# Splitting the next layer's weights: from GpSimd to ScalarE and VectorE, inside the feed-forward chunks

## The chip, the cores and the metric

The kernel runs on one core of one Trainium2 chip. The metric is the device time of one execution in microseconds (us). A core has five engines with a queue of their own each: TensorE (matrix products; PE in the profile, PEld its weight loads), VectorE (DVE), ScalarE (ACT), GpSimd (POOL) and SyncE (SP, which here only issues DMA transfers). The queues run in order and meet at semaphores. A matrix product reads SBUF and writes PSUM, from which VectorE and ScalarE take it.

## The reference, cut to what matters

A macaron block: a six-layer local transformer at half weight, a causal attention over all tokens, and the six-layer transformer again. `x` is 2 x 1024 tokens of 128 numbers, in float32.

```python
for i in range(DEPTH):                                   # DEPTH = 6
    x = attn_layer(shift_tokens(x), Wqkv[i], q_scale[i], k_scale[i], Wo[i]) + x
    x = ffn_layer(shift_tokens(x), ln_g[i], ln_b[i], W1[i], b1[i], W2[i], b2[i]) + x
...
x = x + 0.5 * _L0_ffn_ref(_layernorm(x, axis=-1), ...)   # the loop above
x = x + _L0_attn_ref(_layernorm(x, axis=-1), ...)        # causal attention, 16 heads
x = x + 0.5 * _L0_ffn_ref(_layernorm(x, axis=-1), ...)   # the loop again, same weights
```

`attn_layer` makes q, k and v with one product by `Wqkv` (128 x 3072), normalises q and k per head, scales and rotates them, and attends within windows of 32. `ffn_layer` is a layer norm, a gated product pair with gelu (hidden width 341) and a product back.

## The kernel before

`window_half` (line 236) is one six-layer half and is called twice; `global_attention` lies between. Tokens are worked through in 16 units of 128 tokens (`UNITS`) per layer for attention, and in four chunks of 512 for the feed-forward part. Each engine has its own `layer` function with its order written out by hand; the layers run in a hardware loop `Fori(0, DEPTH - 1)` of five passes, each with `more_layers` true, and a last layer outside it. Between two layers there is thus a boundary at which the next layer's weights are needed, five times in each half.

The float32 product with `Wqkv` is made in three passes of a faster type (`three_passes`, line 453): high part times low part, low times high, high times high. So each layer's weights need a high part `wqkv_hi` (`round_weights`, line 310: three casts of 128x1024) and a low part `wqkv_lo` (`rest_of_weights`, line 316: six subtractions of 128x512), and the rotary tables have to be multiplied with the layer's scales (`tables`, line 324: four products of 128x512). At a boundary all three are GpSimd's, at the end of its loop pass (lines 926 to 931). In the preamble of a half (the block of lines 337 to 371) the casts are ScalarE's, the subtractions GpSimd's and the tables VectorE's; VectorE first makes the norm of all tokens (`normalise`), TensorE turns them and ScalarE copies them out (lines 370, 371).

SyncE issues the loads of weights and scales (`load_projections`, lines 305 and 306) after the last unit's `diagonal` transfers (lines 416, 418), since the weights' buffer lies over the attention's work buffers.

At the end of a layer the last attention units and the chunks are interwoven. In each chunk c: TensorE's `mean(c)` (line 605), VectorE's `centre(c)` (1046), ScalarE's `squares_of(c)` (825), TensorE's `variance(c)` (613), VectorE's `deviation(c)` (a chain `rsqrt` of small steps, lines 155 to 161, each of which waits for the one before, and four products at 1054), TensorE's `spread(c)` (620), VectorE's `normal(c)` (1059, 1061), and for the three pieces j TensorE's `up(c, j)` (636, 637), ScalarE's `gelu(c, j)` (831), VectorE's `hidden(c, j)` (1068) and TensorE's `down(c, j)` (644); `result(c)` (1076) ends it. `residual` (1010, 1012) adds an attention unit's output to `Y`, and `mean(c)` of a later chunk waits for it. In chunk 2 TensorE begins the next layer (`open_first`, lines 686 to 693), for which it waits for `w_split`, the semaphore of the low parts.

GpSimd's own steady work is `rest` (line 887, `xs_lo`, 128x128), `keep` and the rotary products of the attention units (913, 917).

Of the kernel before, what the change touches and what calls it, by code (L numbers as in the profile page):

```python
# [7 lines left out]
P = 128  # L8
NT = T // P
DEPTH, HEADS, DH, WIN = 6, 16, 64, 32  # L10
# [16 lines left out]
def macaron_program(nc, x_in, wqkv_in, wo_in, w1_in, w2_in, vec_in, scale_in, ma_down_in, ma_heads_in,  # L27
# [4 lines left out]
    with ctx:  # L32
# [20 lines left out]
        def bank(b, n=1):  # L53
# [40 lines left out]
        counted = {  # L94
            "tensor": [qk_ready, v_ready, t_ready, s_ready, o_ready, wo_ready, mu_ready, var_ready,
                       rb_ready, w1_ready, w2_ready],
            "scalar": [xs_ready, sq_ready, v_out, t_out, p_ready, pt_ready, pt_sent, o_out, fsq_ready, gel_ready],
            "vector": [qn_ready, cos_ready, s_taken, block_ready, y_ready, norm_step, soft_step,
                       xc_ready, diag_ready, xn_ready, hid_ready, x_ready, var_step, aff_step],
            "gpsimd": [lo_ready, w_hi, w_split, sin_ready, k_cos_ready, turn_ready, k_kept],  # L100
        }

        def done(unit, per=1, part=0):

            return unit * per + part + 1 + CREDIT
# [23 lines left out]
        def plain(eng):  # L129

            eng.sem_inc(passed_sp if eng is nc.sync else passed_pool, 1)
# [104 lines left out]
        def window_half(half, scope):  # L236
# [70 lines left out]

            def round_weights(copy, layer):  # L310
                for n in range(3):
                    cols = slice(INNER * n, INNER * n + INNER)
                    last = copy(wqkv_hi[:, cols], wqkv[:, cols])
                last.then_inc(w_hi, 1)

            def rest_of_weights(g, layer):
                g.wait_ge(w_hi, done(layer))
                plain(g)
                for n in range(6):
                    cols = slice(CHUNK * n, CHUNK * n + CHUNK)  # L320
                    last = g.tensor_tensor(wqkv_lo[:, cols], wqkv[:, cols], wqkv_hi[:, cols], ALU.subtract)
                last.then_inc(w_split, 1)

            def tables(eng, layer):

                eng.wait_ge(cos_ready, done(layer * UNITS - 1))
                eng.wait_ge(k_cos_ready, done(layer * UNITS - 1))
                eng.wait_ge(sin_ready, done(layer * UNITS - 1, 2, 1))
                for n in range(0, NT, 2):
                    last = eng.tensor_tensor(turn[:, n:n + 2].rearrange("p t a e -> p t (a e)"),  # L330
                                             rotary[:, n:n + 2].rearrange("p t a e -> p t (a e)"),
                                             scales.unsqueeze(1).broadcast_to([P, 2, 4 * DH]), ALU.mult)
                last.then_inc(turn_ready, 1)
                eng.wait_ge(turn_ready, done(layer))


            with nc.Block() as block:
                @block.gpsimd
                def _(g):
                    for t in kT + v_last + V + [pT, pT_last]:  # L340
                        last = g.memset(t, 0.0)
                    last.then_inc(set_up, 1)
                    rest_of_weights(g, L0)

                @block.sync
                def _(sp):
                    sp.dma_start(rotary[:], rotary_in).then_inc(w_rot, 16)
                    load_projections(sp, 0)

                @block.vector  # L350
                def _(v):
                    v.memset(X[64:128, :, 0:1], 0.0)
                    v.memset(Y[64:128, :, 0:1], 0.0)
                    normalise(v, ln_x, ln_q)
                    v.wait_ge(w_rot, 16 * (half + 1))
                    v.wait_ge(w_attn, (L0 + 1) * 32)
                    tables(v, L0)

                @block.tensor
                def _(pe):  # L360
                    turn_tokens(pe, 2 * half, ln_x)

                @block.scalar
                def _(a):
                    a.wait_ge(w_attn, (L0 + 1) * 32)
                    round_weights(a.copy, L0)
                    for j in range(4):
                        a.wait_ge(ln_T, 8 * half + j + 1)
                        b, c = j // 2, CHUNK * (j % 2)
                        a.copy(X[0:64, b, c:c + CHUNK], bank(j)[0:64, :])  # L370
                        a.copy(X[64:128, b, c + 1:c + 1 + CHUNK], bank(j)[64:128, :])
# [19 lines left out]
            with nc.Block() as block:  # L391
# [326 lines left out]
                def _(a):  # L718
# [22 lines left out]
                    def layer(l, more_layers):  # L741
# [85 lines left out]
                        def gelu(c, j):  # L827
                            C, m = C0 + c, FP[j]
                            a.wait_ge(w1_ready, done(C, NF, j))
                            a.wait_ge(hid_ready, done(C, NF, j - 2))  # L830
                            a.activation(gel[j % 2][0:m, :], bank(up_bank(c, j) + 1)[0:m, :], ACT.Gelu,
                                         bias=vec[0:m, NF + j:NF + j + 1]).then_inc(gel_ready, 1)
# [11 lines left out]
                        products(last - 1)  # L844
                        gelu(0, 1)
                        diagonal(last)
                        gelu(0, 2)

                        squares_of(2)
# [27 lines left out]

                @block.gpsimd
                def _(g):
                    def layer(l):  # L880
                        U0 = (l + L0) * UNITS

                        def rest(U, k):

                            g.wait_ge(xs_ready, done(U))
                            plain(g)
                            g.tensor_tensor(xs_lo[:, k % 2, :], xs[:, k % 2, :], xs_hi[:, k % 2, :],
                                            ALU.subtract).then_inc(lo_ready, 1)

                        def keep(U, k):  # L890

                            g.wait_ge(s_ready, done(U - 2))
                            b = kT[k % 2]
                            plain(g)
                            g.tensor_copy(b[:, :, :, 0:WIN], b[:, :, :, P:P + WIN]).then_inc(k_kept, 1)

                        def step(i, k, has):
                            U = U0 + 4 * i + k
                            if has(1):
                                keep(U - 1, k - 1)  # L900
                            if has(-1):
                                rest(U + 1, k + 1)
                            if has(0):
                                t = 2 * i + k // 2
                                hd = DH // 2
                                for q in range(2):
                                    g.wait_ge(qn_ready, done(U, 2, q))
                                    g.wait_ge(t_ready, done(U - 1, 4, 2 * q + 1))
                                    plain(g)
                                    for r in range(2):  # L910
                                        tab = turn[:, bass.ds(t, 1), 2 + q, hd * r:hd * r + hd].broadcast_to(
                                            [P, HEADS, hd])
                                        last = g.tensor_tensor(by_sin[:, q, :, hd * r:hd * r + hd],  # L913
                                                               qn[:, q, :, hd * (1 - r):hd * (2 - r)], tab, ALU.mult)
                                    last.then_inc(sin_ready, 1)
                                tab = turn[:, bass.ds(t, 1), 1, :].broadcast_to([P, HEADS, DH])
                                g.tensor_tensor(by_cos[:, 1], qn[:, 1], tab, ALU.mult).then_inc(k_cos_ready, 1)  # L917

                        rest(U0, 0)
                        attention(g, step)  # L920
                        keep(U0 + UNITS - 1, UNITS - 1)

                    with g.Fori(0, DEPTH - 1) as l:
                        layer(l)

                        g.wait_ge(v_ready, done((l + L0) * UNITS + UNITS - 1))
                        g.wait_ge(w_attn, (l + L0 + 2) * 32)
                        plain(g)
                        round_weights(g.tensor_copy, l + L0 + 1)
                        rest_of_weights(g, l + L0 + 1)  # L930
                        tables(g, l + L0 + 1)
                    layer(DEPTH - 1)


                @block.vector
                def _(v):
# [31 lines left out]
                    def layer(l, more_layers):  # L968
# [135 lines left out]
                        hidden(1, 0)  # L1104
                        deviation(2)
                        hidden(1, 1)
                        hidden(1, 2)
                        normal(2)
                        residual(W0 + 3, 3, 3)
# [1 line left out]

                        centre(3)
                        hidden(2, 0)
                        deviation(3)
                        hidden(2, 1)
                        hidden(2, 2)
                        normal(3)
                        result(2)
# [619 lines left out]
```

## Time and profile before

| | |
|---|---|
| three runs | 4581.92, 4590.59 and 4597.36 us, median 4590.59 |
| profiled execution | 4582.56 us, its span 4580.8 us |
| granted TensorE clock, mean over the span | 0.957 |
| TensorE (PE) busy | 4004.9 us, 87% |
| TensorE's weight loads (PEld) busy | 3095.6 us, 68% |
| VectorE (DVE) busy | 3724.4 us, 81% |
| ScalarE (ACT) busy | 2587.9 us, 56% |
| GpSimd (POOL) busy | 2040.4 us, 45% |

These shares are averages over all stages. The timeline, on which the rows further down rest, lists an engine's instructions in order of time: start in us from the span's start, duration in us, engine, line of the kernel, operation, what it writes and reads, shape, and how many alike were put together; a bracket gives the idle time of the engine just ahead of it and who ended it. SPq is SyncE's queue.

### The profile page before, as it was taken

How to read it: one execution, taken by the hardware profiler on the slowest of the kernel's cores; microseconds unless marked ns; L12 is line 12 of the kernel's file. 1: busy time of each engine (PE TensorE's matmuls, PEld its weight loads, DVE VectorE, ACT ScalarE, POOL GpSimd, SP SyncE). 2: the span in 40 equal slices, each digit the busy share in tenths (PEclk: the TensorE clock that was granted, in tenths of full speed). 3: DMA queues.
4: the chain of work that ended last, by engine and by line, in shares of the span. 5: the costliest groups of instructions: out<-in, count | busy, mean ns of one | idle time of the engine just before them, and what ended most of it. 6: DMA issues, size and time to landing. Idle time of an engine off the chain costs nothing. (4 is left out here: it accounts for less than half of the span.)

```text
span 4580.8 us, 113416 instructions
## 1 busy us (share of the span) xinstructions
PE 4004.9 (87%) x42352; PEld 3095.6 (68%) x42352; DVE 3724.4 (81%) x7539; ACT 2587.9 (56%) x4124; POOL 2040.4 (45%) x1530
## 2 busy tenths in 40 slices
PE   5988989989989989948858779889899899898998
PEld 4866857858858768615536558678588587586785
DVE  7988979979979989745325289899799799898996
ACT  4755746737747647512413457467477476475674
POOL 5644536535536455320010056355365354464561
PEclk9999999999999999977978989999999999999999
DMA  2111111111111111140030011111111111111111
GB/s 60 27 39 23 27 35 29 27 36 26 28 34 28 40 23 27 19 98 1 2 83 2 14 38 26 37 27 28 38 25 27 36 26 35 30 26 41 24 27 23
DMA packets 436340, 142.17 MB, mean 31 GB/s; under 512 B 413008, under 2 KB 419152, under 8 KB 433872
## 3 DMA queue, kind: packets, MB, share of 16 engines
q1 hardware_dynamic: 434608, 131.33, 13.2%
q8 instruction: 359, 5.88, 0.5%
q10 hardware_dynamic: 1152, 3.15, 0.3%
q14 instruction: 221, 1.81, 0.1%
HBM read 38.72 MB, written 1.05 MB: 9 GB/s over the span
## 5 line engine op out<-in xcount | busy, mean ns | idle before, releaser
L913 POOL TENSOR_TENSOR pool<-pool 128x512 f32<-128x512 f32 x768 | 1170.5, 1554 | 1169.4 <-DVE pool L957 1169.2
L528 PE MATMUL psum<-squares,pool 128*128 128x128 f32 x3072 | 702.1, 276 | 62.2 <-ACT pool L751 26.7
L530 PE MATMUL psum<-squares,pool 128*128 128x128 f32 x3072 | 696.3, 274 | 0.0
L738 ACT ACTIVATE pool<-psum 128x1024 f32<-128x1024 f32 x384 | 394.2, 1026 | 384.2 <-PE psum L457 384.2
L562 PE MATMUL psum<-pool 128*64 128x128 f32 x6144 | 543.3, 291 | 21.3 <-DMA pool<-pool 19.3
L758 ACT COPY pool<-psum 64x512 f32<-64x512 f32 x768 | 447.7, 583 | 176.8 <-PE psum L530 171.1
L455 PE MATMUL psum<-wqkv_hi,xs_lo 128*128 128x512 f32 x1152 | 524.5, 455 | 23.7 <-DVE pool L957 16.2
L528 PEld LDWEIGHTS psum<-squares,pool 128*128 128x128 f32 x3072 | 431.3, 140 | 125.1 <-ACT pool L785 48.6
L941 DVE TENSOR_REDUCE pool<-pool 128x16 f32<-128x1024 f32 x384 | 453.0, 1212 | 48.3 <-ACT pool L738 42.2
L917 POOL TENSOR_TENSOR pool<-pool 128x1024 f32<-128x1024 f32 x192 | 458.4, 2388 | 0.0
L456 PE MATMUL psum<-wqkv_lo,xs_hi 128*128 128x512 f32 x1152 | 457.2, 397 | 0.0
L457 PE MATMUL psum<-wqkv_hi,xs_hi 128*128 128x512 f32 x1152 | 456.3, 396 | 0.0
L957 DVE TENSOR_TENSOR pool<-psum,pool 128x1024 f32<-128x1024 f32 x384 | 445.9, 1200 | 3.7 <-DVE pool L161 2.9
L502 PE MATMUL psum<-pool 128*128 128x128 f32 x3072 | 390.8, 279 | 61.8 <-ACT pool L758 58.3
L530 PEld LDWEIGHTS psum<-squares,pool 128*128 128x128 f32 x3072 | 432.8, 141 | 15.7 <-issue 0.2
L502 PEld LDWEIGHTS psum<-pool 128*128 128x128 f32 x3072 | 359.3, 191 | 111.1 <-ACT pool L758 93.5
L563 PE MATMUL psum<-pool 128*64 128x32 f32 x6144 | 422.0, 206 | 0.0
L563 PEld LDWEIGHTS psum<-pool 128*64 128x64 f32 x6144 | 420.1, 136 | 0.0
L562 PEld LDWEIGHTS psum<-pool 128*64 128x64 f32 x6144 | 340.7, 137 | 97.1 <-issue 62.3
L966 DVE TENSOR_TENSOR pool<-pool 128x1024 f32<-128x1024 f32 x192 | 393.4, 2049 | 7.8
L547 PEld LDWEIGHTS psum<-pool 128*32 128x32 f32 x12288 | 326.8, 109 | 87.0 <-issue 77.9
L547 PE MATMUL psum<-pool 128*32 128x128 f32 x12288 | 381.9, 274 | 1.3
(168 smaller groups left out, 7749.5 us busy)
## 6 DMA issues: line engine op xcount, KB each, us to landing
pool<-pool SPq DMA_DIRECT2D x768, 64.0 KB, 2.5
pool<-pool SPq DMA_DIRECT2D x192, 128.0 KB, 2.4
pool<-in_wqkv SPq DMA_DIRECT2D x12, 1536.0 KB, 6.1
k_st<-turn_st SPq DMA_DIRECT2D x8, 1536.0 KB, 21.7
pool<-in_wo SPq DMA_DIRECT2D x12, 512.0 KB, 3.3
pool<-in_w SPq DMA_DIRECT2D x12, 341.0 KB, 3.0
pool<-in_w SPq DMA_DIRECT2D x12, 192.0 KB, 2.9
rotary<-in_rotary SPq DMA_DIRECT2D x2, 1024.0 KB, 4.9
```

The source lines that it names most:

```text
L455: pe.matmul(o, xs_lo[:, k % 2, :], wqkv_hi[:, c], start=True, stop=False)
L456: pe.matmul(o, xs_hi[:, k % 2, :], wqkv_lo[:, c], start=False, stop=False)
L457: return pe.matmul(o, xs_hi[:, k % 2, :], wqkv_hi[:, c], start=False, stop=True)
L502: last = pe.matmul(bank(7)[:, 0:P], wo[:, c, :], oT[:, c, :], start=(c == 0), stop=(c == PAIRS - 1))
L528: pe.matmul(o, by_cos[:, p // 2, 2 * c:2 * c + 2, :], ident, start=True, stop=False, is_transpose=True)
L530: last = pe.matmul(o, by_sin[:, p // 2, 2 * c:2 * c + 2, :], ident, start=False, stop=True, is_transpose=True)
L547: last = pe.matmul(o, qT[:, c, WIN * w:WIN * w + WIN], kT[k % 2][:, c, :, WIN * w:WIN * w + 2 * WIN], start=False, stop=(c % 4 == 3))
L562: pe.matmul(o, V[k % 4][:, DH * h:DH * h + DH], pT[:, h, :], start=True, stop=False)
L563: last = pe.matmul(o[:, 0:WIN], v_last[k % 2][:, DH * h:DH * h + DH], pT_last[:, h, :], start=False, stop=True)
L913: last = g.tensor_tensor(by_sin[:, q, :, hd * r:hd * r + hd], qn[:, q, :, hd * (1 - r):hd * (2 - r)], tab, ALU.mult)
L917: g.tensor_tensor(by_cos[:, 1], qn[:, 1], tab, ALU.mult).then_inc(k_cos_ready, 1)
L941: last = v.tensor_reduce(ss[:, HEADS * q:HEADS * (q + 1)], sq[:, INNER * q:INNER * (q + 1)].rearrange("p (h e) -> p h e", e=DH), AX.X, ALU ...
```

## The change

Every layer's split and tables leave GpSimd. ScalarE makes the high parts, at a boundary in feed-forward chunk 0, between `diagonal(last)` and `gelu(0, 2)`, behind a wait for the loads. VectorE makes all six low parts in chunk 1, between `hidden(1, 1)` and `hidden(1, 2)`, and the tables in chunk 2, two products ahead of `deviation(3)` and two ahead of `hidden(2, 2)`. In the preambles the low parts go from GpSimd to VectorE, behind the norm and ahead of the tables. The semaphores `w_hi`, `w_split` and `turn_ready` change hands with them.

```diff
-            "gpsimd": [lo_ready, w_hi, w_split, sin_ready, k_cos_ready, turn_ready, k_kept],
+            "gpsimd": [lo_ready, sin_ready, k_cos_ready, k_kept],
...
-            def round_weights(copy, layer):
+            def round_weights(a):
                 for n in range(3):
                     cols = slice(INNER * n, INNER * n + INNER)
-                    last = copy(wqkv_hi[:, cols], wqkv[:, cols])
+                    last = a.copy(wqkv_hi[:, cols], wqkv[:, cols])
                 last.then_inc(w_hi, 1)
 
-            def rest_of_weights(g, layer):
-                g.wait_ge(w_hi, done(layer))
-                plain(g)
-                for n in range(6):
+            def rest_of_weights(v, layer, pieces):
+
+                v.wait_ge(w_hi, done(layer))
+                for n in pieces:
                     cols = slice(CHUNK * n, CHUNK * n + CHUNK)
-                    last = g.tensor_tensor(wqkv_lo[:, cols], wqkv[:, cols], wqkv_hi[:, cols], ALU.subtract)
-                last.then_inc(w_split, 1)
...
+                    last = v.tensor_tensor(wqkv_lo[:, cols], wqkv[:, cols], wqkv_hi[:, cols], ALU.subtract)
+                if 5 in pieces:
+                    last.then_inc(w_split, 1)
+
+            def tables(v, layer, pieces):
+
+                v.wait_ge(cos_ready, done(layer * UNITS - 1))
+                v.wait_ge(k_cos_ready, done(layer * UNITS - 1))
+                v.wait_ge(sin_ready, done(layer * UNITS - 1, 2, 1))
+                for n in pieces:
+                    last = v.tensor_tensor(turn[:, 2 * n:2 * n + 2].rearrange("p t a e -> p t (a e)"),
+                                           rotary[:, 2 * n:2 * n + 2].rearrange("p t a e -> p t (a e)"),
+                                           scales.unsqueeze(1).broadcast_to([P, 2, 4 * DH]), ALU.mult)
+                if 3 in pieces:
+                    last.then_inc(turn_ready, 1)
...
-                    rest_of_weights(g, L0)
...
-                    tables(v, L0)
+                    rest_of_weights(v, L0, range(6))
+                    tables(v, L0, range(4))
...
                         diagonal(last)
+                        if more_layers:
+                            a.wait_ge(v_ready, done(last))
+                            a.wait_ge(w_attn, (l + L0 + 2) * 32)
+                            round_weights(a)
                         gelu(0, 2)
...
-                        g.wait_ge(v_ready, done((l + L0) * UNITS + UNITS - 1))
-                        g.wait_ge(w_attn, (l + L0 + 2) * 32)
-                        plain(g)
-                        round_weights(g.tensor_copy, l + L0 + 1)
-                        rest_of_weights(g, l + L0 + 1)
-                        tables(g, l + L0 + 1)
-                    layer(DEPTH - 1)
+                    layers(g, layer)
...
                         hidden(1, 1)
+                        if more_layers:
+                            rest_of_weights(v, l + 1 + L0, range(6))
                         hidden(1, 2)
...
                         hidden(2, 0)
+                        if more_layers:
+                            tables(v, l + 1 + L0, (0, 1))
                         deviation(3)
                         hidden(2, 1)
+                        if more_layers:
+                            tables(v, l + 1 + L0, (2, 3))
                         hidden(2, 2)
```

## Rows read from the trace of the kernel before

**Rows 1.** Timeline of SyncE's queue (SPq) at the first layer boundary.
```profile
313.56 0.33 SPq L306 DMA_DIRECT2D pool<-in_scale  x1
```

**Rows 2.** Timeline of GpSimd at the first boundary.
```profile
320.19 3.01 POOL L313 CAST wqkv_hi<-pool 128x1024 fp32r<-128x1024 f32 x3 [28.57 <-DMA pool<-in_scale]
323.38 6.33 POOL L321 TENSOR_TENSOR wqkv_lo<-pool,wqkv_hi 128x512 fp32r<-128x512 f32 x6 [0.18 <-POOL wqkv_hi L313]
329.68 4.94 POOL L330 TENSOR_TENSOR pool<-rotary,pool 128x512 f32<-128x512 f32 x4
335.21 0.41 POOL L887 TENSOR_TENSOR xs_lo<-pool,xs_hi 128x128 fp32r<-128x128 f32 x1 [0.59 <-POOL pool L330]
```

**Rows 3.** Timeline of VectorE, first boundary, chunk 1's deviation and what follows.
```profile
328.02 0.16 DVE L155 TENSOR_SCALAR pool<-psum 128x4 f32<-128x4 f32 x1 [3.85 <-PE psum L613]
...
329.77 1.20 DVE L160 TENSOR_TENSOR pool<-pool 128x4 f32<-128x4 f32 x1
...
335.27 0.37 DVE L161 SCALAR_TENSOR_TENSOR pool<-pool 128x4 f32<-128x4 f32 x1
335.67 0.88 DVE L1054 TENSOR_SCALAR pool<-squares,pool 128x128 f32<-128x128 f32 x4
...
338.71 0.69 DVE L1059 TENSOR_TENSOR pool<-pool,psum 128x512 f32<-128x512 f32 x1 [0.85 <-PE psum L620]
...
340.19 0.30 DVE L1012 TENSOR_TENSOR Y<-psum,X 64x128 f32<-64x128 f32 x1
```

**Rows 4.** The same in chunk 2: deviation(3), and hidden(2,2).
```profile
347.06 0.16 DVE L155 TENSOR_SCALAR pool<-psum 128x4 f32<-128x4 f32 x1 [0.62 <-PE psum L613]
...
349.32 0.87 DVE L1054 TENSOR_SCALAR pool<-squares,pool 128x128 f32<-128x128 f32 x4
...
353.61 0.75 DVE L1068 SCALAR_TENSOR_TENSOR pool<-psum,pool 85x512 f32<-85x512 f32 x1 [2.76 <-ACT pool L831]
```

**Rows 5.** Timeline of TensorE, first boundary: down(0), mean(2), spread(2), mean(3).
```profile
317.13 2.74 PE L644 MATMUL psum<-pool 128*128 128x512 f32 x6
319.71 1.02 PE L605 MATMUL psum<-Y,mean_w 128*128 128x512 f32 x2
...
336.60 2.07 PE L620 MATMUL psum<-pool,ones 128*128 128x512 f32 x2 [4.18 <-DVE pool L1054]
...
341.88 1.25 PE L605 MATMUL psum<-Y,mean_w 128*128 128x512 f32 x2
```

**Rows 6.** A stretch of 2 us: length, busy PE PEld DVE ACT POOL; PEclk, DMA, GB/s.
```profile
336.00:338.00 2.00, 1.40 (x2) 0.83 (x3) 1.86 (x5) 0.00 (x0) 0.00 (x0) 0.50 0.00 0
```

**Rows 7.** Timeline of ScalarE, first boundary, chunk 0: last diagonal copy, gelu(0,2).
```profile
313.57 0.63 ACT L773 COPY pool<-pool 32x512 f32<-32x512 f32 x1
315.55 0.68 ACT L831 ACTIVATE pool<-psum,pool 85x512 f32<-85x512 f32 x1 [1.34 <-PE psum L637]
```

**Rows 8.** The cast's line 313, ScalarE's part: ns min/median/max, first and last start.
```profile
L313 ACT CAST wqkv_hi<-pool x6: 1039/1040/1045, 19.0 to 2640.1; 128x1024 fp32r<-128x1024 f32 x6
```

**Rows 9.** Timeline of VectorE, first boundary, chunk 0: hidden(0,2) and the residual.
```profile
316.26 0.75 DVE L1068 SCALAR_TENSOR_TENSOR pool<-psum,pool 85x512 f32<-85x512 f32 x1 [2.99 <-ACT pool L831]
...
318.39 0.29 DVE L1012 TENSOR_TENSOR Y<-psum,X 64x128 f32<-64x128 f32 x1
```

**Rows 10.** Timeline of VectorE in the first half's preamble: norm chain, tables.
```profile
22.36 0.95 DVE L159 TENSOR_TENSOR ln_s<-ln_s 128x16 f32<-128x16 f32 x1
...
27.53 1.01 DVE L161 SCALAR_TENSOR_TENSOR ln_s<-ln_s 128x16 f32<-128x16 f32 x1
...
31.42 2.50 DVE L330 TENSOR_TENSOR pool<-rotary,pool 128x512 f32<-128x512 f32 x4
```

**Rows 11.** Timeline of VectorE at the last boundary: the residual ahead of mean(3).
```profile
4234.21 0.30 DVE L1012 TENSOR_TENSOR Y<-psum,X 64x128 f32<-64x128 f32 x1
```

**Rows 12.** Timeline of TensorE at the last boundary: mean(3).
```profile
4234.73 1.02 PE L605 MATMUL psum<-Y,mean_w 128*128 128x512 f32 x2
```

**Rows 13.** Timeline of ScalarE in the first half's preamble: the last copy.
```profile
36.86 0.58 ACT L371 COPY X<-psum 64x512 f32<-64x512 f32 x1
```

More of the change, by code:

```diff
@@ L96, in macaron_program @@
                        rb_ready, w1_ready, w2_ready],
-            "scalar": [xs_ready, sq_ready, v_out, t_out, p_ready, pt_ready, pt_sent, o_out, fsq_ready, gel_ready],
+            "scalar": [xs_ready, sq_ready, v_out, t_out, p_ready, pt_ready, pt_sent, o_out, fsq_ready, gel_ready, w_hi],
             "vector": [qn_ready, cos_ready, s_taken, block_ready, y_ready, norm_step, soft_step,
-                       xc_ready, diag_ready, xn_ready, hid_ready, x_ready, var_step, aff_step],
-            "gpsimd": [lo_ready, w_hi, w_split, sin_ready, k_cos_ready, turn_ready, k_kept],
+                       xc_ready, diag_ready, xn_ready, hid_ready, x_ready, var_step, aff_step, w_split, turn_ready],
+            "gpsimd": [lo_ready, sin_ready, k_cos_ready, k_kept],
         }
@@ L320, in rest_of_weights @@
                     cols = slice(CHUNK * n, CHUNK * n + CHUNK)
-                    last = g.tensor_tensor(wqkv_lo[:, cols], wqkv[:, cols], wqkv_hi[:, cols], ALU.subtract)
-                last.then_inc(w_split, 1)
[L324 to L334, printed above, removed]
+                    last = v.tensor_tensor(wqkv_lo[:, cols], wqkv[:, cols], wqkv_hi[:, cols], ALU.subtract)
@@ L365, in _ @@
                     a.wait_ge(w_attn, (L0 + 1) * 32)
-                    round_weights(a.copy, L0)
+                    round_weights(a)
                     for j in range(4):
@@ L846, in layer @@
                         diagonal(last)
+                        if more_layers:
+                            a.wait_ge(v_ready, done(last))
+                            a.wait_ge(w_attn, (l + L0 + 2) * 32)
+                            round_weights(a)
                         gelu(0, 2)
@@ L879, in _, with layer @@
                 def _(g):
-                    def layer(l):
+                    def layer(l, more_layers):
                         U0 = (l + L0) * UNITS
@@ L921, in layer @@
                         keep(U0 + UNITS - 1, UNITS - 1)
-                    with g.Fori(0, DEPTH - 1) as l:
-                        layer(l)
-                        g.wait_ge(v_ready, done((l + L0) * UNITS + UNITS - 1))
-                        g.wait_ge(w_attn, (l + L0 + 2) * 32)
-                        plain(g)
-                        round_weights(g.tensor_copy, l + L0 + 1)
-                        rest_of_weights(g, l + L0 + 1)
-                        tables(g, l + L0 + 1)
-                    layer(DEPTH - 1)
+                    layers(g, layer)
                 @block.vector
```

## Prediction

> **What bounds the kernel now.** TensorE is busiest over the whole span, but the change touches only the passage from one layer to the next, so I read the share of busy time once and then only that passage: ten boundaries (five in each half), and the two preambles. I walked the first boundary, 310 to 356 us, engine by engine in the timeline. The reader is to see there who is late at each step, not who is busy.
>
> The loads of the next layer's weights are issued by SyncE at 313 us, behind the transfers of the last unit's diagonal blocks [rows 1]. GpSimd waits for them until 320.19, and then works in one row: high parts, low parts, tables, 14.4 us in all [rows 2]. Nobody asks for its results before TensorE's first product of the next layer, which is queued behind mean(3) at 341.88 [rows 5], so none of GpSimd's own time is on the path. What costs is beside it. In chunk 1's deviation VectorE has a chain of small steps, each waiting for the one before. In its middle one step takes 1.20 us, though it handles 128x4 elements [rows 3], and the steps are that long just as long as GpSimd's two-input operations run (each of its four tables lasts a quarter of 4.94 us [rows 2]). Chunk 3's chain, with GpSimd idle, takes the ordinary 0.2 us a step [rows 4]. TensorE stands still for 4.18 us behind the slow chain, and then starts at half speed: the granted clock is 0.50 there, 1.2 of 2.4 GHz, and a pair of records that takes 1.02 us at mean(2) takes 2.07 at spread(2) [rows 5, 6].
>
> **Part 1: high parts to ScalarE in chunk 0 (the new wait).** ScalarE ends the last diagonal copy at 313.57 + 0.63 = 314.20 and runs gelu(0,2) at 315.55 [rows 7]. The change puts the wait for the loads between the two. GpSimd's row says when they have landed: 320.19 [rows 2]. Nothing in the change issues them sooner, since SyncE's order is untouched and what it waited for was the diagonal's transfers. So ScalarE stands for 6.0 us, then casts: 1040 ns for 128x1024, three times, from ScalarE's own casts in the preamble [rows 8]; with the 3.01 us that the trio took on GpSimd the end is 323.2. gelu(0,2) is 7.65 us late. Queued behind it on ScalarE are squares_of(2) and all of chunk 1. On VectorE hidden(0,2), which stood at 316.26, comes at 323.9, and behind it in order are normal(1), the residual and result(0). They have no slack but the 1.0 us between the residual's end, 318.39 + 0.30 [rows 9], and TensorE's mean(2) at 319.71 [rows 5]. Cost: 7.65 - 1.0 = 6.65 us.
>
> TensorE can do two of chunk 0's three down products (2.74 us for the three [rows 5]) and is then idle from 318.9 to 324.7. That is 5.8 us, longer than the 4.18 us after which the clock was found at 0.50 [rows 5, 6]. A pair of matmul records of 128x512 takes 0.86 us at the full clock (mean(2) at 319.71 to the next at 320.57) and about twice that at half. The mean and the first pairs of up(1,0) then lie on the path. If two pairs are slow the price is 1.7 us, if none 0, if four 3.4; the slow stretch of before lasted from 336.60 to about 342 [rows 5], some 5 us, of which the last down product and a wait would take nearly 2. I take 1.5.
>
> **Part 2: GpSimd out of VectorE's way.** Chunk 1's deviation ran from 328.02 to the diagonal at 335.67, 7.65 us [rows 3]; chunk 3's, without company, from 347.06 to 349.32, 2.26 us [rows 4]. Gain 5.4 us. It lies on the path, since TensorE's spread(2) waited for it [rows 5].
>
> **Part 3: low parts to VectorE between hidden(1,1) and hidden(1,2).** VectorE has made four products of 128x512 with both inputs in SBUF in 2.50 us, in the preamble [rows 10], some 0.6 each and 0.1 once. Six subtractions are 3.7 us; by the slowest row of that shape (0.69 each [rows 3]) 4.2. No wait covers them: hidden(1,2), normal(2), the residual and result(1) are queued behind. Their wait for the high parts is over at 323.2 and costs nothing; TensorE's wait for the low parts ends at about 344, ahead of mean(3), which then stands at 346 or later.
> What comes next does give something back. VectorE waited 0.85 us for spread(2) ahead of normal(2), and TensorE's mean(3) at 341.88 came 1.39 us after the residual's end at 340.49, because down(1) ran at half clock [rows 3, 5]. With 3.7 us put in, both are over beforehand: 2.2 us recovered. At the last boundary mean(3) came only 0.22 us after the residual [rows 11, 12], which makes 1.1. I take 1.4 for all ten.
>
> The one operation that GpSimd keeps here is xs_lo, 0.41 us [rows 2], beside which one 0.17 us step took 0.37 [rows 3]. In the new order it falls at about 340, where the subtractions start; I price it at 0 to 0.2 us and put it into the range only. The Trainium skill speaks against the change at this place: "SBUF — State Buffer", section "Who interferes with whom", has a VectorE instruction with two SBUF inputs and a GpSimd instruction that reads SBUF exclude each other for a whole instruction. By that rule a subtraction could stand behind all of xs_lo, 0.41 us a boundary, and the sum would be 4 us more where the row makes it 2.
>
> **Part 4: tables to VectorE in chunk 2.** Two of them are 1.3 us. Ahead of deviation(3) there are 0.62 us of waiting [rows 4], so the first two cost 0.7; hidden(2,1), behind them, is what TensorE's up(2,2) starts on. The second two lie before hidden(2,2), in a wait of 2.76 us [rows 4], and cost nothing; without that cover they would cost 1.3.
>
> **Part 5: the two preambles.** There six steps of the norm's chain, from 22.36 to 28.5, take 1.05 us apiece instead of 0.2 beside GpSimd's subtractions [rows 10]. These go to VectorE behind the norm, so the six steps give back 5.1 us. ScalarE's last copy, which ends the block, moves from 36.86 + 0.58 = 37.44 [rows 13] to 32.3. VectorE's end moves from 33.9 to 33.9 - 5.1 + 3.7 = 32.5, which is now the later. Gain 4.9 us a half, 9.8 in all; nothing, if something else slowed those steps.
>
> **The sum.** Per boundary 6.65 + 1.5 - 5.4 + 3.7 - 1.4 + 0.7 = 5.75 us; ten make 57.5, less 9.8 is +47.7 us. The profiled execution took 4582.6 us around a span of 4580.8; with the change it would take 4630.3. That execution lies at the lower edge of the three times of before (4581.9 to 4597.4), 8 us under their median, so the same sum on the median is 4638.
>
> **The rivals.**
> *A: the loads are not waited for.* The price of part 1 hangs on the 6.0 us wait alone. If the loads had landed by 314.2, gelu(0,2) would be 1.66 us late, 0.65 after the slack, TensorE would keep its clock, and a boundary would come to 0.65 - 5.4 + 3.7 - 1.4 + 0.7 = -1.75 us. The whole is then -27 us: 4563, faster. The kernel breaks even where that wait is 2.7 us. For it speaks only that GpSimd may see a landing later than ScalarE would; against it that the loads are issued at 313 and cannot be over by 314.2.
> *B: part of the wait is absorbed.* Were it 1.3 to 4.1 us, by an earlier landing or by slack that I don't see, the time would lie within 0.3% of before: about 4590. Against it: VectorE and ScalarE are strictly ordered, and I found 1.0 us of slack.
> *C: TensorE keeps its clock in chunk 1.* Then 1.5 us fall away, 4.25 a boundary: +33, 4623. For it: two down products run at the start of the time in which nothing else does, and the rows show only one length of pause at one place. Against: this pause is longer than that one.
> *D: everything dear.* Clock cost 3.4 instead of 1.5, subtractions 4.2, xs_lo 0.2, nothing recovered by the waits (1.4 more): 9.75 a boundary, +88, 4678; half of these would be 4658.
> *E: the preambles give nothing:* 9.8 us more, 4648.
> That GpSimd goes on disturbing the chain cannot be: no large operation is left for it there.
>
> **How the numbers follow.** Forecast as summed (E lies inside it): 0.57. C: 0.16. D: 0.13. B: 0.07. A: 0.07. About 0.3% (14 us) is what a measurement of this kernel can tell from no change. Faster by more is A, 0.07; within it is B, 0.07; slower is the rest, 0.86. The range leaves out A and B and the far end of D: 4608 to 4668.
>
> **What would show it.** Right: in the profile of the changed kernel ScalarE stands about 6 us ahead of its casts at each boundary, released by the load; TensorE is idle some 5.8 us ahead of chunk 0's last down product, with a granted clock of 0.5 behind it; chunk 1's chain takes 2.3 us; the six subtractions take 3.7; each half starts 4.9 us earlier. Wrong: the casts begin right behind the diagonal copies; the subtractions take over 5 us; or the next layer's first product stands less than 3 us later than its old distance from the diagonal copies.

## The result and the profile after

The changed kernel takes 4650.8 us (median) against 4586.3 of the kernel before: a ratio of 1.0149, 95% interval 1.0125 to 1.0173. The forecast was 4638, and its direction held. The profiled execution took 4645.1 us, 62.5 more than that of before, where the steps had summed to +47.7. One of the four executions of experiment e2 further down took 11970 us; it is left out of e2's median and ratio, and its cause is not known.

First the change's instructions. The timeline of ScalarE and SyncE's queue at the first boundary (line numbers move by one or a few: 832 is gelu, 826 squares_of, 774 the diagonal copies), which answers to [rows 1, 7]:

```profile
309.89 0.33 SPq L306 DMA_DIRECT2D pool<-in_scale  x1
```
```profile
309.90 0.63 ACT L774 COPY pool<-pool 32x512 f32<-32x512 f32 x1
316.01 2.94 ACT L313 CAST wqkv_hi<-pool 128x1024 fp32r<-128x1024 f32 x3 [5.48 <-DMA pool<-in_scale]
318.86 0.68 ACT L832 ACTIVATE pool<-psum,pool 85x512 f32<-85x512 f32 x1
324.91 0.63 ACT L826 ACTIVATE pool<-pool 128x512 f32<-128x512 f32 x1 [5.38 <-DVE pool L1042]
```

ScalarE stands 5.48 us, released by the load, and gelu(0,2) starts 9.5 us after the loads are issued instead of 2.5. The view that groups a line shows it for the whole kernel: casts x36, all on ScalarE, and 77.1 us of idle time ahead of them in 12 places, the ten boundaries and the two preambles.

```profile
L313 ACT CAST wqkv_hi<-pool x36: 1039/1040/1045, 19.0 to 4268.4; 128x1024 fp32r<-128x1024 f32 x36
DMA pool<-in_scale: 77.1, 12
```

TensorE in the same place (645 is down, 606 mean, 637 and 638 up, 621 spread), against [rows 5], and stretches of 2 us with the granted clock in the third column from the end, against [rows 6]:

```profile
313.45 1.89 PE L645 MATMUL psum<-pool 128*128 128x512 f32 x4
320.37 2.07 PE L645 MATMUL psum<-pool 85*128 85x512 f32 x2 [5.03 <-DVE pool L1064]
322.24 1.91 PE L606 MATMUL psum<-Y,mean_w 128*128 128x512 f32 x2
323.94 1.91 PE L637 MATMUL psum<-pool 128*128 128x512 f32 x2
325.65 1.44 PE L638 MATMUL psum<-pool 128*128 128x512 f32 x2
...
336.90 1.02 PE L621 MATMUL psum<-pool,ones 128*128 128x512 f32 x2
337.76 1.02 PE L645 MATMUL psum<-pool 128*128 128x512 f32 x2
340.77 1.13 PE L645 MATMUL psum<-pool 85*128 85x512 f32 x2 [2.00 <-DVE pool L1064]
342.45 1.12 PE L606 MATMUL psum<-Y,mean_w 128*128 128x512 f32 x2 [0.55 <-DVE Y L1008]
```
```profile
318.00:320.00 2.00, 0.00 (x0) 0.00 (x0) 0.43 (x1) 1.53 (x3) 0.00 (x0) 0.92 0.00 0
320.00:322.00 2.00, 1.63 (x2) 0.50 (x2) 1.94 (x5) 0.00 (x0) 0.00 (x0) 0.50 0.00 0
322.00:324.00 2.00, 2.00 (x4) 0.91 (x4) 1.50 (x2) 0.00 (x0) 0.00 (x0) 0.50 0.00 0
324.00:326.00 2.00, 2.00 (x4) 0.94 (x3) 0.69 (x1) 0.63 (x1) 0.00 (x0) 0.50 0.00 0
```

Two of three down products, a pause of 5.03 us, then the half clock, with pairs at 1.9 us that take 1.02 at full speed. Further down is a second pause, of 2.00 us, behind the low parts. VectorE's own rows (1064 is hidden, 1050 the diagonal, 1055 normal), against [rows 3]:

```profile
332.66 0.16 DVE L155 TENSOR_SCALAR pool<-psum 128x4 f32<-128x4 f32 x1 [3.98 <-PE psum L614]
...
333.33 0.16 DVE L160 TENSOR_TENSOR pool<-pool 128x4 f32<-128x4 f32 x1
...
334.92 0.88 DVE L1050 TENSOR_SCALAR pool<-squares,pool 128x128 f32<-128x128 f32 x4
335.71 0.74 DVE L1064 SCALAR_TENSOR_TENSOR pool<-psum,pool 128x512 f32<-128x512 f32 x1
336.37 3.69 DVE L321 TENSOR_TENSOR wqkv_lo<-pool,wqkv_hi 128x512 fp32r<-128x512 f32 x6
339.98 0.74 DVE L1064 SCALAR_TENSOR_TENSOR pool<-psum,pool 85x512 f32<-85x512 f32 x1
```

The chain that took 7.65 us takes 2.26; the same step that took 1.20 takes 0.16. The six low parts take 3.69 us, and hidden(1,2) waits behind them.

**All ten boundaries in one table.** For each boundary I took from the timelines the start of seven marks, less the start of SyncE's issue of the weights' load, and averaged over the ten. "End" is the issue of the next feed-forward vectors' load, which waits for result(3). The rest of a layer hardly moves (263.8 us before, 264.1 after, from that load to the next issue, the first layer of each half included), so the boundary's length tells the kernel's time.

| kernel | gelu(0,2) | mean(2) | chain 1 starts | its diagonal | mean(3) | chain in chunk 2 starts | end |
|---|---|---|---|---|---|---|---|
| before | 2.4 | 6.5 | 14.8 | 22.6 | 28.1 | 33.1 | 57.7 |
| changed | 10.0 | 13.3 | 23.3 | 25.7 | 33.2 | 39.8 | 64.4 |
| change | +7.5 | +6.8 | +8.5 | +3.1 | +5.1 | +6.7 | +6.6 |

### The profile page after: what moved, and what is told of

Its sections match the earlier page's. It is cut to its first block and busy times, and to the rows that moved or that the text cites. A ratio compares the mean times of both kernels' runs of the same rounds, so it can differ in the third digit from the quotient of the medians.

```text
span 4643.3 us, 113400 instructions
## 1 busy us (share of the span) xinstructions
PE 4027.1 (87%) x42352; PEld 3097.2 (67%) x42352; DVE 3734.9 (80%) x7651; ACT 2617.4 (56%) x4154; POOL 1884.6 (41%) x1388
## 5 line engine op out<-in xcount | busy, mean ns | idle before, releaser
L529 PE MATMUL psum<-squares,pool 128*128 128x128 f32 x3072 | 703.1, 276 | 62.5 <-ACT pool L752 32.6
L563 PEld LDWEIGHTS psum<-pool 128*64 128x64 f32 x6144 | 339.9, 136 | 101.7 <-issue 65.8
L892 POOL TENSOR_TENSOR xs_lo<-pool,xs_hi 128x128 fp32r<-128x128 f32 x192 | 80.0, 417 | 806.8 <-ACT xs_hi L731 806.6
```

What stands on the lines that cost most here:

```text
L529: pe.matmul(o, by_cos[:, p // 2, 2 * c:2 * c + 2, :], ident, start=True, stop=False, is_transpose=True)
L563: pe.matmul(o, V[k % 4][:, DH * h:DH * h + DH], pT[:, h, :], start=True, stop=False)
```

## The experiments

Two theories were held against each other. W: the wait for the loads ahead of gelu(0,2), with TensorE's clock behind it, is what costs. V: VectorE's added work costs, and ScalarE's wait comes out of idle time. Each ratio is against the kernel before in the same runs; the last column is the boundary's length by the table's method.

| kernel | median us | ratio, 95% interval | boundary |
|---|---|---|---|
| before | 4586 | | 57.7 |
| changed | 4650.8 | 1.0149, 1.0125 to 1.0173 | 64.4 |
| e1, casts behind gelu(0,2) | 4560.8 | 0.9958, 0.9940 to 0.9975 | 56.7 |
| e2, and VectorE's work in its pauses | 4525.0 | 0.9873, 0.9841 to 0.9905 | 52.1 |
| e3, preambles alone | 4575.5 | 0.9978, 0.9960 to 0.9995 | 58.0 |
| e4, ScalarE's casts alone | 4610.7 | 1.0056, 1.0039 to 1.0074 | 60.1 |
| e5, tables to VectorE alone | 4530.5 | 0.9880, 0.9848 to 0.9911 | 52.1 |
| e6, wait kept, low parts in the gap | 4602.0 | 1.0036, 1.0016 to 1.0055 | 60.4 |
| e7, only the wait ahead of gelu(0,2) | 4622.2 | 1.0073, 1.0049 to 1.0096 | 61.9 |
| e8, e5 and the preambles | 4517.3 | 0.9849, 0.9822 to 0.9876 | 52.3 |
| e9, low parts shared | 4525.7 | 0.9862, 0.9837 to 0.9886 | 51.7 |

### e1: the casts behind gelu(0,2)

```diff
                         diagonal(last)
-                        if more_layers:
-                            a.wait_ge(v_ready, done(last))
-                            a.wait_ge(w_attn, (l + L0 + 2) * 32)
-                            round_weights(a)
                         gelu(0, 2)
+                        if more_layers:
+                            a.wait_ge(v_ready, done(last))
+                            a.wait_ge(w_attn, (l + L0 + 2) * 32)
+                            round_weights(a)
```

> The changed kernel with one step moved: ScalarE's casts, with their wait for the loads, stand behind gelu(0,2) instead of ahead of it. Theory W (the wait ahead of gelu(0,2) is what costs, with TensorE's half clock behind it): gelu(0,2) is back at 2.5 us after the issue of the loads, the casts end at about 10.2, one us into what was ScalarE's pause, mean(2) is back at 6.7, and the granted clock stays 1.00 there; a boundary loses 6.85 + 1.63 us of what the changed kernel spends, and the kernel stands at about 4565, faster than before (4586). Theory V (VectorE's low parts and tables are what costs, the wait merely comes out of other idle time): at most 1 or 2 us a boundary come back, and the kernel stays above 4630.

4560.8 us: one step back in ScalarE's order takes 90 us off the changed kernel, and it is then faster than before. ScalarE's timeline:

```profile
311.49 0.68 ACT L832 ACTIVATE pool<-psum,pool 85x512 f32<-85x512 f32 x1 [1.34 <-PE psum L638]
315.83 2.94 ACT L313 CAST wqkv_hi<-pool 128x1024 fp32r<-128x1024 f32 x3 [3.66 <-DMA pool<-in_scale]
318.67 0.63 ACT L826 ACTIVATE pool<-pool 128x512 f32<-128x512 f32 x1
```

It still waits 3.66 us for the load, but in a pause that it had anyway. Theory V falls as the whole explanation. The same marks show where VectorE's work does count: mean(2) at 6.7 and the chain at 15.0 as before, its diagonal at 17.3, but mean(3) only at 24.9, 7.6 us after the diagonal, where e2, without low parts in between, needs 4.3. Nor is that all. TensorE's rows from behind the low parts on:

```profile
332.07 1.13 PE L645 MATMUL psum<-pool 85*128 85x512 f32 x2 [2.00 <-DVE pool L1064]
333.75 2.08 PE L606 MATMUL psum<-Y,mean_w 128*128 128x512 f32 x2 [0.55 <-DVE Y L1008]
335.62 1.52 PE L637 MATMUL psum<-pool 128*128 128x512 f32 x2
```

The granted clock, 1.00 until then, falls to 0.50 behind the low parts at all ten boundaries of e1, though chunk 0 has no long pause any more. From mean(3) to the next chain it takes 7.2 us on average, where the changed kernel's boundaries without such a fall need 5.5 or 5.6. So the boundary wins 7.7 us of the 8.5 expected.

### e2: VectorE's work in its own pauses

```diff
                         hidden(1, 0)
+                        if more_layers:
+                            rest_of_weights(v, l + 1 + L0, range(6))
                         deviation(2)
                         hidden(1, 1)
-                        if more_layers:
-                            rest_of_weights(v, l + 1 + L0, range(6))
                         hidden(1, 2)
...
                         hidden(2, 0)
-                        if more_layers:
-                            tables(v, l + 1 + L0, (0, 1))
                         deviation(3)
                         hidden(2, 1)
                         if more_layers:
-                            tables(v, l + 1 + L0, (2, 3))
+                            tables(v, l + 1 + L0, range(4))
                         hidden(2, 2)
```

> As the kernel with the casts behind gelu(0,2), and VectorE's work moved into its own pauses: all six low parts between hidden(1,0) and deviation(2), where the kernel before has 3.85 us of idle time, and all four tables ahead of hidden(2,2), where it has 2.76. Theory W: 3.7 us of low parts cost about 0.9 where they stand (the casts end late), the tables nothing, and what remains is the gain of 5.3 us a boundary from GpSimd's absence, less what TensorE's clock gave: about 4 to 5 us a boundary, 4535. Theory V, in its form that VectorE cannot take 6.2 us more per boundary without loss: no better than the kernel with the casts behind gelu(0,2).

4525.0 us, and a boundary 5.6 us shorter than before, where 4 to 5 and 4535 were expected. VectorE does the same 6.2 us of new work per boundary, and the boundary falls from e1's 56.7 to 52.1: mean(3) comes 2.8 us earlier, and from there to the next chain it takes 5.05 us instead of 7.2, with two tables out of the way and the granted clock at 1.00. The rows show the low parts ending where the chain starts:

```profile
319.45 0.75 DVE L1064 SCALAR_TENSOR_TENSOR pool<-psum,pool 128x512 f32<-128x512 f32 x1 [1.75 <-ACT pool L832]
320.12 3.69 DVE L321 TENSOR_TENSOR wqkv_lo<-pool,wqkv_hi 128x512 fp32r<-128x512 f32 x6
323.73 0.15 DVE L155 TENSOR_SCALAR pool<-psum 128x4 f32<-128x4 f32 x1
```

### e3: the preambles alone

```diff
                 @block.gpsimd
...
-                    rest_of_weights(g, L0)
...
                     v.wait_ge(w_attn, (L0 + 1) * 32)
+                    v.wait_ge(w_hi, done(L0))
+                    for n in range(6):
+                        cols = slice(CHUNK * n, CHUNK * n + CHUNK)
+                        last = v.tensor_tensor(wqkv_lo[:, cols], wqkv[:, cols], wqkv_hi[:, cols], ALU.subtract)
+                    last.then_inc(w_split, 1)
                     tables(v, L0)
```

> The kernel before with the change's preambles alone: there VectorE makes the low parts, behind the norm and ahead of the tables; at the boundaries all is as before. If the preamble's gain is as forecast, each half's layers begin 4.3 to 4.9 us earlier and the kernel stands 8.6 to 9.8 us under before. If, as the changed kernel's marks hint (its first loads are issued only 3.7 and 2.2 us earlier relative to the half's start), part of it is given back inside the first layer, it is about 6 us.

The medians give -9.4 us, but the interval goes from -18 to -2, so it bears out a gain without telling 9.8 from 6. The profiled execution's time is 6.5 less.

### e4: ScalarE's casts alone

```diff
                         diagonal(last)
+                        if more_layers:
+                            a.wait_ge(v_ready, done(last))
+                            a.wait_ge(w_attn, (l + L0 + 2) * 32)
+                            round_weights(a.copy, l + L0 + 1)
                         gelu(0, 2)
...
-                        g.wait_ge(v_ready, done((l + L0) * UNITS + UNITS - 1))
                         g.wait_ge(w_attn, (l + L0 + 2) * 32)
                         plain(g)
-                        round_weights(g.tensor_copy, l + L0 + 1)
                         rest_of_weights(g, l + L0 + 1)
```

> The kernel before with one part of the change alone: at a boundary ScalarE makes the high parts in chunk 0, ahead of gelu(0,2), behind the wait for the loads; low parts and tables stay with GpSimd. Theory W: gelu(0,2) is 7.5 us late, TensorE pauses and runs at 0.50 behind it, so that chunk 1's chain begins 8.5 us late; by then GpSimd is through (it ends 21.6 us after the issue, the chain begins at 23.3), so the chain takes 2.3 us, not 7.7. The boundary is then +8.5 - 5.3 = +3.2 us, less what TensorE's clock gives back in chunk 1 (1 us): +22 to +32 in all, 4608 to 4618. Theory V: without VectorE's added work nothing much is lost, within 10 us of before.

4610.7 us, in the range named. One part of the change alone, with GpSimd still making all low parts and tables, makes the kernel slower than before. It also tests who held up the chain, since GpSimd makes the same low parts and tables, and they are over before the chain begins:

```profile
326.87 6.52 POOL L321 TENSOR_TENSOR wqkv_lo<-pool,wqkv_hi 128x512 fp32r<-128x512 f32 x6 [33.81 <-ACT wqkv_hi L313]
333.34 4.97 POOL L330 TENSOR_TENSOR pool<-rotary,pool 128x512 f32<-128x512 f32 x4
```
```profile
339.94 0.16 DVE L155 TENSOR_SCALAR pool<-psum 128x4 f32<-128x4 f32 x1 [3.98 <-PE psum L613]
...
340.61 0.16 DVE L160 TENSOR_TENSOR pool<-pool 128x4 f32<-128x4 f32 x1
...
342.19 0.88 DVE L1056 TENSOR_SCALAR pool<-squares,pool 128x128 f32<-128x128 f32 x4
```

GpSimd ends at 338.3, the chain begins at 339.9 and takes 2.25 us.

### e5: the tables alone to VectorE

```diff
                 last.then_inc(turn_ready, 1)
-                eng.wait_ge(turn_ready, done(layer))
...
-                        tables(g, l + L0 + 1)
...
                         hidden(2, 1)
+                        if more_layers:
+                            tables(v, l + 1 + L0)
                         hidden(2, 2)
```

> The kernel before with one part alone: the boundary's tables go from GpSimd to VectorE, all four ahead of hidden(2,2), where VectorE had 2.76 us of idle time. Casts and low parts stay with GpSimd and nobody waits for them anew. If GpSimd's two-input operations hold up the chain in chunk 1, only the end of the low parts (to 16.7 us after the issue of the loads, the chain begins at 15.0) still does: the chain takes about 3.7 us instead of 7.7, TensorE pauses some 1.5 us instead of 4.2 and keeps its clock, and a boundary loses 4 to 5 us: about 4540. If the slow steps had another cause (the small operations themselves, or the loads), the chain stays at 7.7 and the kernel at 4586.

4530.5 us. This edit adds 2.5 us of work to VectorE, where it is idle, and takes 57 us off the kernel before (4587.8 in the same runs). A boundary is 5.6 us shorter, more than the 4 to 5 expected: 4.0 of it is the chain, which takes 3.75 us on average instead of 7.7, and the rest lies between its diagonal and mean(3), where TensorE no longer runs at half clock. The chain beside the end of GpSimd's low parts (320.04 + 3.02 of casts, then until 329.58):

```profile
323.23 6.35 POOL L321 TENSOR_TENSOR wqkv_lo<-pool,wqkv_hi 128x512 fp32r<-128x512 f32 x6 [0.18 <-POOL wqkv_hi L313]
```
```profile
328.65 0.94 DVE L159 TENSOR_TENSOR pool<-pool 128x4 f32<-128x4 f32 x1
329.63 0.17 DVE L160 TENSOR_TENSOR pool<-pool 128x4 f32<-128x4 f32 x1
```

The step that stands in GpSimd's way ends when GpSimd does (329.59), and the next is quick. The granted clock is 1.00 in all ten boundaries, from 2 to 34 us after the issue of the loads.

### e6: the wait kept, the low parts in the gap

```diff
                         hidden(1, 0)
+                        if more_layers:
+                            rest_of_weights(v, l + 1 + L0, range(6))
                         deviation(2)
                         hidden(1, 1)
-                        if more_layers:
-                            rest_of_weights(v, l + 1 + L0, range(6))
```

and the tables as in e2.

> The changed kernel with ScalarE's casts and their wait left ahead of gelu(0,2), but the low parts between hidden(1,0) and deviation(2) and all tables ahead of hidden(2,2). The low parts then fit in front of the chain (hidden(1,0) ends at about 19.3 after the issue, the chain begins at 23.3), TensorE has no pause of 2 us in chunk 1, and the second fall of its clock, seen in five or six of the changed kernel's ten boundaries, is gone. The boundary is 60 us instead of 64.4, as in the kernel with ScalarE's casts alone, and with the preambles' gain the kernel stands at about 4600. If the second fall came from the first pause and not from the low parts, it is still there, and the boundary is over 61.

4602.0 us, boundary 60.4. The second fall of the clock, behind the low parts, is gone in all ten: from mean(3) to the chain in chunk 2 there are 5.0 to 5.1 us everywhere, where the changed kernel, with two tables in between, has 5.5 or 5.6 in four boundaries and 7.1 to 7.3 in six. So the second fall belongs to where the low parts stand, not to the first pause; e1 shows the same from the other side, since there the first pause is gone and the second fall is not.

### e7: only the wait ahead of gelu(0,2)

```diff
                             a.wait_ge(w_attn, (l + L0 + 2) * 32)
-                            round_weights(a)
                         gelu(0, 2)
+                        if more_layers:
+                            round_weights(a)
```

> The changed kernel with only the wait for the loads ahead of gelu(0,2) and the three casts behind it. It tells the wait from the 3 us of casts, and the price of TensorE's clock from both. gelu(0,2) comes 4.5 us late instead of 7.5, TensorE's pause is about 2.0 to 2.5 us instead of 5. If the clock does not fall after such a pause, 3.0 + 1.6 us a boundary come back (59.8, kernel about 4605); if it falls all the same, 3.0 (61.4, about 4620).

4622.2 us, boundary 61.9: the three casts are worth 2.5 us of the 64.4, and the wait, with the fall of the clock behind it, the further 5.2 down to e1's 56.7. The clock falls all the same, here behind a pause of 2.66 us:

```profile
312.98 1.89 PE L645 MATMUL psum<-pool 128*128 128x512 f32 x4
317.52 1.13 PE L645 MATMUL psum<-pool 85*128 85x512 f32 x2 [2.66 <-DVE pool L1065]
319.19 2.08 PE L606 MATMUL psum<-Y,mean_w 128*128 128x512 f32 x2 [0.55 <-DVE Y L1009]
```
```profile
317.00:319.00 2.00, 1.13 (x2) 0.30 (x2) 1.95 (x5) 2.00 (x3) 0.00 (x0) 1.00 0.00 0
319.00:321.00 2.00, 1.81 (x2) 0.84 (x3) 1.64 (x3) 0.51 (x1) 0.00 (x0) 0.51 0.00 0
```

### e8 and e9: a version that beats both

e8 puts e5 and e3 together; the edits are those shown.

> Two parts that each won alone, together: the boundary's tables to VectorE ahead of hidden(2,2), and the change's preambles (low parts by VectorE behind the norm). They touch different stretches, so the gains should add: about 57 us for the first and 9 for the second, 4521. If the second is given back in the first layer, 4530.

e9 also gives VectorE the last two low parts at a boundary, between hidden(1,0) and deviation(2), and GpSimd the first four. TensorE then waits for both engines' parts, through a second semaphore:

```diff
                         hidden(1, 0)
+                        if more_layers:
+                            low_parts(v, l + 1 + L0, (4, 5))
                         deviation(2)
```

> As the kernel with tables and preambles, and of the six low parts at a boundary VectorE makes the last two between hidden(1,0) and deviation(2), where it is idle for 3.85 us; GpSimd makes four. GpSimd then ends at about 14.5 after the issue of the loads, ahead of the chain (15.0), so the chain takes 2.3 us instead of 3.5: about 1 us a boundary less, 4510. If both engines' subtractions hold each other up so long that they reach into the chain, nothing is gained.

e8 is the fastest of all by its median, 4517.3 us, 1.5% under the kernel before, and the gains add as expected (4521). Its interval overlaps those of e2 and e5, so the order among the three is not shown. e9 shortens the boundary from 52.3 to 51.7, little more than half of what was expected, and its median is 4525.7; the intervals of the two overlap, so it is no improvement that was shown. In its rows the two engines' low parts hold each other up: 2.50 us for VectorE's two, which take 1.3 alone (line 329 here), and 5.14 for GpSimd's four, where four of its six took 4.2 before [rows 2].

```profile
322.32 2.50 DVE L329 TENSOR_TENSOR wqkv_lo<-pool,wqkv_hi 128x512 fp32r<-128x512 f32 x2
```
```profile
321.69 5.14 POOL L322 TENSOR_TENSOR wqkv_lo<-pool,wqkv_hi 128x512 fp32r<-128x512 f32 x4 [0.18 <-POOL wqkv_hi L314]
```

## Why the prediction was right in its direction, and where it was short

Point by point, by the prediction's own steps.

- **What bounds.** Held. The slow steps in chunk 1's chain were GpSimd's doing: e4 has the low parts and tables over before the chain, which then takes 2.26 us, and e5 moves only the tables, which leaves 3.75 of 7.7.
- **Part 1, the wait.** Forecast 7.65 and after the slack 6.65; measured 7.5 and 6.8 on average. The landing of the loads, read off GpSimd's row, was a good guide for ScalarE; at the first boundary, where it was read, ScalarE stood 5.48 us instead of 6.0, and gelu(0,2) was 7.0 late. e1 shows that the wait and its casts cost 90 us of the kernel at this place and next to nothing one place further down, where mean(2) stands at 6.7 against 6.5 before.
- **Part 1, TensorE's clock.** Forecast 1.5, from bounds 0 and 3.4; measured 8.5 - 6.8 = 1.7. No row fixed a value between these bounds, so that it came so near is partly luck. Rival C (no fall) is refuted by the granted clock of 0.50, and e7 shows a fall even behind half the pause.
- **Part 2.** Forecast a gain of 5.4; measured 8.5 - 3.1 = 5.4 on average.
- **Part 3.** 3.69 us for the six, as forecast. With what the waits gave back the forecast was 2.3; measured 5.1 - 3.1 = 2.0. The collision with xs_lo did not come: at the first boundary xs_lo ran at 335.77 beside hidden(1,1), which has one input in SBUF, and was over at 336.18, before the first subtraction at 336.37, and at the other nine it was over in time as well. That xs_lo would start so early was not foreseen. By the Trainium skill's "SBUF — State Buffer", section "Who interferes with whom", the collision could have cost up to 0.41 us, an estimate from xs_lo's own row; no run here tells what a subtraction loses where the two meet.
- **Part 4 and what was missing behind part 3.** From mean(3) to the next chain 0.7 was forecast and 1.5 measured (6.64 - 5.16). The tables themselves were sized well: in the four boundaries without a second fall of the clock this stretch is 0.5 longer than before. The term that was put at nothing, without a reason, is TensorE's clock behind the low parts. In the other six boundaries the stretch is 2.0 to 2.2 longer: TensorE, idle for 2.0 to 2.4 us behind the low parts and 0.55 more behind the residual, comes back at half clock for mean(3) and up(2,0). I looked for a fall only behind the long pause in chunk 0 and noted of chunk 1 only that waits were given back. Six times 1.7 is 10 us. e1 and e6 show that this fall hangs on the low parts' place. The last boundary's rows:

```profile
4291.05 1.13 PE L645 MATMUL psum<-pool 85*128 85x512 f32 x2 [2.40 <-DVE pool L1064]
4292.73 2.06 PE L606 MATMUL psum<-Y,mean_w 128*128 128x512 f32 x2 [0.55 <-DVE Y L1008]
4294.57 1.83 PE L637 MATMUL psum<-pool 128*128 128x512 f32 x2
```
```profile
4294.00:4296.00 2.00, 2.00 (x3) 0.73 (x3) 0.91 (x2) 0.46 (x1) 0.00 (x0) 0.50 0.00 0
```

- **Part 5, the preambles.** The first vectors' load comes 5.2 us earlier in the first half and, from the half's first load, 4.9 in the second (forecast 4.9). In the profiled execution some is given back: the first layers are 1.5 and 2.6 us longer than before. Why is open. e3's interval is too wide to settle it, and in its profiled execution they are 0.5 and 2.6 longer, in e8's 0.0 and 0.6, so the loss is not the same in every kernel with these preambles.
- **The sum.** Ten boundaries measure 66.4 against 57.5 forecast, and the second fall's 10 us are more than the difference. Taking off 10.1 for the preambles leaves 56.3; the remaining 6 us of the 62.5 lie in stretches in which the change edits nothing: 2.4 in the rest of the layers (the 4.1 of the first ones included), 2.2 behind the last boundary and 1.6 in the middle part. Single executions of the kernel before differ by more, up to 28 us.
- **Rivals.** A and B needed the loads to be there earlier than GpSimd's row said; e1 got A's kind of result by asking later. D named a dearer clock, but in chunk 0, where it was not. E is refuted by the loads that come 5.2 and 4.9 us earlier, though part of that was given back.

## What to carry to other kernels

Before a wait for a transfer is put into an in-order queue, read off when that transfer lands and place the wait behind the last instruction that somebody needs before then: here one place further down was worth 90 us. When work leaves an engine for the sake of its neighbour, move the part that collides most (here the tables) into the neighbour's own idle time; that small edit won 57 us where the whole move lost 64. The whole move is no worse once each piece stands in a pause: e2 has the changed kernel's work on the same engines and takes 4525.0 us. And price every new pause of TensorE, not only the longest, since each may bring the half clock with it.

## What the runs showed of the hardware that was not expected

- TensorE's granted clock was at 0.50 not only behind a pause like the 4.18 us of the kernel before: it fell in e7 behind one of 2.66 us followed by two matmul records and 0.55 us of idle time, and at the last boundary of the changed kernel behind 2.40, 1.13 of work and 0.55. In the same kernel's first boundary 2.00, 1.13 and 0.55 us were followed by records of 1.12 us, full speed. The same code went either way from one boundary to the next: with 1.99 to 2.40 us of idle time behind the low parts the clock fell at six of ten boundaries of the changed kernel, at seven of e7 and at all ten of e1.
- A short VectorE step with two inputs in SBUF, beside a GpSimd operation of the same kind, ended with that operation rather than being slowed in proportion: 0.94 us in e5 against 0.16 alone, up to 329.59, where GpSimd's row ends at 329.58. By the Trainium skill's "SBUF — State Buffer", section "Who interferes with whom", the second waits until the first has finished; the trace agrees. Between long operations both lose: in e9 two subtractions take 2.50 us on VectorE, against 1.3 alone.
